# Merging the partial sums of a state-space scan in halves, and other groups multiplied on ScalarE

### Which function is being tuned?

```python
h = tower(token_ids, var_ids)                    # features, layer norm, small MLP: 512 x 192 per sequence
x = layernorm(h)
# attention stage, D = 192 channels, N = 16 states
bc = x @ W_bc; B, C = bc[..., :16], bc[..., 16:]
delta = clamp(rmsnorm(softplus(x @ W_dt @ W_dtp + b_dt)))
half = 0.5 * delta[..., None] * A
A_bar = (1 + half) / (1 - half)
Bx = sqrt(delta)[..., None] * B[:, :, None, :] / (1 - half) * (0.5 * (x + x_prev))[..., None]
all_h = linear_scan(A_bar, Bx)                   # along the 512 tokens, for 192 x 16 rows
y = sum_n C[..., n] * all_h[..., n]
h1 = h + y + D_param * x
# feed-forward stage with quantized weights and activations, 192 -> 768 -> 192
out = h1 + quant(gelu(quant(layernorm(h1)) @ wq1 ...)) @ wq2 ...
```

### Which lines change?

The merge and the wait for it are made in halves of the token blocks (two of four each). Batch 1's skip term moves on GpSimd from group 4 to group 7, behind batch 0's merge. The long product of `w` is written in two operations. ScalarE's groups become 1 and 3 of batch 0 and 0, 2 and 4 of batch 1 (8, 10, 12), so VectorE sums one group more in all. The addition of the bias for batch 0 moves one group later, behind `w`; the quantization, rounding, down matmul and scaling of batch 0 move one tile later.

```diff
--- before.py
+++ after.py
@@ -75,8 +75,8 @@
     TILES = GROUPS * TG
     VR, WR, AR, ER = 3, 4, 6, 6
 
-    BY_ACT = (1, 3, 5, 9, 11, 13)
-    PRODUCTS_AT = (6, 12, 18, 30, 36, 42)
+    BY_ACT = (1, 3, 8, 10, 12)
+    PRODUCTS_AT = (6, 12, 27, 33, 39)
     JOIN = 6
     LO, HI = 0.0001, 10.0
     MID, HALF = (HI + LO) / 2.0, (HI - LO) / 2.0
@@ -347,8 +347,10 @@
 
             b, g = divmod(group, GROUPS)
             slot, of_states = group % WR, bc[b][:, :, 2 * g:2 * g + 2].unsqueeze(3)
-            first = eng.tensor_tensor(w[:, slot, :, 0:2, :], s[b][:, :, 0:P].unsqueeze(2).broadcast_to([P, JB, 2, P]),
-                                      of_states.broadcast_to([P, JB, 2, P]), ALU.mult)
+            for half in range(2):
+                js = slice(half * JB // 2, (half + 1) * JB // 2)
+                first = eng.tensor_tensor(w[:, slot, js, 0:2, :], s[b][:, js, 0:P].unsqueeze(2).broadcast_to([P, JB // 2, 2, P]),
+                                          of_states[:, js].broadcast_to([P, JB // 2, 2, P]), ALU.mult)
             if group == 0:
                 first.then_inc(first_w_ready, 1)
             return eng.tensor_tensor(w[:, slot, :, 2, :].rearrange("p j (a d) -> p j a d", a=2),
@@ -378,7 +380,7 @@
 
         STATISTICS_AT, SHIFT_H1_AT, QUANT_H1_AT, ROUND_H1_AT, XQ_AT = 2, 4, 5, 5, 6
         UP_AT, SCALE_AT = (9, 10, 11, 13, 14, 16), (11, 16)
-        QUANT_AT, ROUND_AT, DOWN_AT, SCALED_AT = (13, 18), (14, 18), (20, 22), 20
+        QUANT_AT, ROUND_AT, DOWN_AT, SCALED_AT = (14, 19), (15, 19), (21, 23), 21
 
 
         FRONT_AT = {("act", -4): (("sum_squares", 1),),
@@ -518,9 +520,12 @@
 
             def merge(b):
 
+                so_far = acc_before(b * GROUPS + JOIN)
                 pool.wait_ge(prod_added, products_before((b + 1) * GROUPS))
-                pool.wait_ge(acc_step, acc_before(b * GROUPS + JOIN))
-                pool.tensor_tensor(skip[b][:, :, :], skip[b][:, :, :], acc[b][:, :, :], ALU.add).then_inc(merged, 1)
+                for half in range(2):
+                    part = slice(half * JB // 2, (half + 1) * JB // 2)
+                    pool.wait_ge(acc_step, so_far - JB * (1 - half))
+                    pool.tensor_tensor(skip[b][:, part, :], skip[b][:, part, :], acc[b][:, part, :], ALU.add).then_inc(merged, 1)
 
             def add_products(group):
 
@@ -558,7 +563,6 @@
                     build_w(1)
                 if group == GROUPS + 1:
                     rstd_of_h1()
-                    add_down_bias(0)
                 if group + 2 < BATCH * GROUPS:
                     build_w(group + 2)
                 if group == 0:
@@ -566,12 +570,14 @@
                     skip_terms(0)
                 if group == 2:
                     scaled_input(1)
-                if group == 4:
+                if group == GROUPS - 1:
                     skip_terms(1)
                 if group - 1 in BY_ACT:
                     add_products(group - 1)
                 if group % GROUPS == JOIN:
                     merge(group // GROUPS)
+                if group == GROUPS + 2:
+                    add_down_bias(0)
                 if group == BATCH * GROUPS - 1:
                     first_result(0)
             pool.wait_ge(acc_step, acc_before(BATCH * GROUPS))
@@ -1089,14 +1095,15 @@
                 if acc_before(group) == acc_before(GROUPS * b):
                     dve.wait_ge(started, JB * (b + 1))
                 dve.wait_ge(eT_ready, 2 * group + half + 1)
-                if g == JOIN:
-                    dve.wait_ge(merged, b + 1)
+                joins = g == JOIN
+                if joins:
+                    dve.wait_ge(merged, 2 * b + half + 1)
                 for nn in range(2):
                     n = N + 2 * g + nn
                     for j in (2 * half, 2 * half + 1):
                         step = acc_before(group) + JB * half + 2 * nn + j % 2
                         after(dve, acc_step, step - 1 if nn else step - JB)
-                        so_far = skip[b] if g == JOIN and nn == 0 else acc[b]
+                        so_far = skip[b] if joins and nn == 0 else acc[b]
                         nc.vector.scalar_tensor_tensor(acc[b][:, j, :], e_ps[:, j, nn * D:(nn + 1) * D],
                                                        bc[b][:, j, n:n + 1], so_far[:, j, :], ALU.mult,
                                                        ALU.add).then_inc(acc_step, 1)
```

### What does the profiler show before the change?

One profiled execution on the slowest core, in us unless ns is written; L12 is line 12 of the kernel. 1 busy time (PEld: TensorE's weight loads), 2 busy tenths in 40 slices (PEclk: granted clock), 3 DMA queues, 4 the chain that ended last, 5 costly groups with the idle time before them and its releaser, 6 DMA issues.

```text
span 193.7 us, 2917 instructions; the slowest of 8 cores (188.6 to 193.7 us)
## 1 busy us (share of the span) xinstructions
PE 153.0 (79%) x1021; PEld 124.3 (64%) x1021; DVE 146.3 (76%) x329; ACT 107.7 (56%) x218; POOL 105.3 (54%) x92
## 2 busy tenths in 40 slices
PE   7299099898999577899829579587995978299992
PEld 5288076556479476789729568475784878286472
DVE  6424177898989999999942399995993983988494
ACT  2010103546999799989363033199699593015860
POOL 4880023311009999399999980699939319113000
PEclk9859759999999999999985978999997899879758
DMA  4677700000000000000000000000000000100102
GB/s 36 106 166 133 130 14 0 0 0 0 3 0 2 0 3 3 0 0 3 0 0 0 0 0 3 0 0 0 5 2 0 0 3 0 41 0 3 41 0 81
DMA packets 5538, 3.78 MB, mean 19 GB/s; under 512 B 2402, under 2 KB 4948, under 8 KB 5524
## 3 DMA queue, kind: packets, MB, share of 16 engines
q1 hardware_dynamic: 4980, 3.56, 9.3%
q0 software_dynamic: 256, 0.03, 0.5%
q10 hardware_dynamic: 288, 0.01, 0.1%
HBM read 2.81 MB, written 0.79 MB: 19 GB/s over the span
## 4 chain that ended last, share of the span: by engine, by line
PE 32%; ACT 20%; POOL 20%; DVE 13%; issue 7%; DMA 7%; DVEq 0%; POOLq 0%
POOL skip L532 7%; PE banks L1196 7%; DVE e L1081 6%; DMA feat<-in_tok_table,tok_sb 6%; ACT abar L726 5%; ACT prod L736 5%; PE banks L1353 4%; PE banks L1330 3%; POOL w L350 3%; POOL feat L452 3%; DVE acc L1100 3%; PE banks L1375 2%; PE banks L1374 2%; POOL w L354 2%; PE banks L1214 2%
## 5 line engine op out<-in xcount | busy, mean ns | idle before, releaser
L1330 PE MATMUL banks<-bidiag,w 128*128 128x129 f32 (+1 forms) x384 | 51.5, 288 | 12.3 <-DVE e L1081 8.4
L1081 DVE TENSOR_TENSOR_SCAN e<-banks,abar 128x512 f32<-128x512 f32 x48 | 56.0, 1205 | 4.5 <-PE banks L1330 4.5
L1330 PEld LDWEIGHTS banks<-bidiag,w 128*128 128x128 f32 x384 | 47.9, 201 | 14.5 <-DVE e L1081 8.5
L350 POOL TENSOR_TENSOR w<-s,bc 128x1024 f32<-128x1024 f32 x15 | 29.6, 1972 | 13.5 <-DVE s L1005 13.5
L1353 PE MATMUL banks<-ident,e 128*128 128x128 f32 x192 | 29.9, 310 | 5.9 <-DVE e L1081 3.8
L726 ACT ACTIVATE abar<-xT_lo,abias_lo 128x512 f32<-128x512 f32 x32 | 22.6, 734 | 21.3 <-DVE e L1081 21.2
L1353 PEld LDWEIGHTS banks<-ident,e 128*128 128x128 f32 x192 | 24.9, 160 | 9.4 <-issue 5.4
L1100 DVE SCALAR_TENSOR_TENSOR acc<-banks,bc,acc 128x192 f32<-128x192 f32 x72 | 24.9, 406 | 6.2 <-PE banks L1353 6.1
L532 POOL TENSOR_TENSOR skip<-skip,prod 128x768 f32<-128x768 f32 x12 | 21.8, 1818 | 13.7 <-ACT prod L736 13.2
L1196 PE MATMUL banks<-up 128*128 128x256 bf16 x120 | 18.0, 298 | 1.4 <-DVE wx_hi L835 1.4
L476 POOL TENSOR_SCALAR rstd<-mv 128x4 f32<-128x4 f32 x5 | 2.0, 401 | 29.7 <-DVE mv L870 29.7
(11 more groups left out here) (217 smaller groups left out, 251.3 us busy)
## 6 DMA issues: line engine op xcount, KB each, us to landing
out_h<-xn SPq DMA_DIRECT2D x4, 192.0 KB, 2.0
w2raw<-in_ffn_w2T SPq DMA_DIRECT2D x1, 576.0 KB
vid_b<-in_var_ids SPq DMA_DIRECT2D x2, 256.0 KB, 5.6
wraw_lo<-in_ffn_w1T SPq DMA_DIRECT2D x1, 384.0 KB, 6.5
aa_row<-in_alpha_a SPq DMA_DIRECT2D x1, 384.0 KB, 8.1
wraw_hi<-in_ffn_w1T SPq DMA_DIRECT2D x1, 192.0 KB, 10.2
feat<-in_tok_table,tok_sb POOLq DMA_INDIRECT x8, 3.9
aw_row<-in_alpha_w SPq DMA_DIRECT2D x1, 96.0 KB
```

Of the source, the lines that this page charges most:

```text
L350: first = eng.tensor_tensor(w[:, slot, :, 0:2, :], s[b][:, :, 0:P].unsqueeze(2).broadcast_to([P, JB, 2, P]), of_states.broadcast_to([P, JB ...
L1081: nc.vector.tensor_tensor_scan(e[:, tile % ER, :], v_ps[:, tile % VR, :], abar[:, tile % AR, :], 0.0, ALU.add, ALU.mult).then_inc(scan_don ...
L1330: last = nc.tensor.matmul(v_ps[:, tile % VR, j * P:j * P + cols], w[:, group % WR, j, r, :], bidiag[:, 0:cols], start=(j == 0), stop=(j == ...
```

### How long did it take before?

| | |
|---|---|
| Measured | 195.16 us median of 3 (192.98 to 197.05) |
| Profiled execution | 195.47 us; its slowest core, shown here, spans 193.7 us |
| Busy, share of the span | TensorE 79%, VectorE 76%, ScalarE 56%, GpSimd 54% |
| Scan on VectorE | 48 of 1205 ns |
| Sum of a group on VectorE | 8 operations of 406 to 407 ns |
| Products of a group on ScalarE | 8 of 431 ns |
| Adding a product or `acc` on GpSimd, 128x768 | about 1.8 us |
| `w` on GpSimd, 128x1024 and 128x512 | 1972 and 1104 ns |

### What happened to the run time?

The kernel now needs 7.4% less time.

The changed kernel takes 179.33 us (median of 4 runs, 178.81 to 182.91), the kernel before 194.39 us (median of 4); the ratio is 0.926, with a 95% interval from 0.916 to 0.936. The forecast was 186.5 us with a range of 183 to 190.5, so the change brings 15.1 us where 8.7 us were expected of the first median.

A forecast was written before the change was run, and what follows sets the result against it. GpSimd was taken to set the pace in batch 0's second half, with VectorE otherwise full. 195.2 less 6.3 (batch 0) and 2.7 (batch 1) gave 186.2, taken as 186.5 us, range 183 to 190.5.

The forecast's parts named there:

- the account of batch 0: Second half of batch 0: the first sum after the merge starts at 103.5 instead of 109.77 us, giving 6.3 us.
- The step: Ahead of batch 0's merge: GpSimd sets the pace, its chain loses 7.4 us; VectorE's 3.3 us of sums partly fill idle time.
- The steps of this sum: Batch 0: w ends at 98.2 and 101.3, merge's second half about 103.3, first sum after it starts at 103.5 us.
- The price of the split: GpSimd in batch 0: splitting four long products gives back about 0.2 us each, two of 1.06 for one of about 1.9.
- Batch 1: forecast 2.5 to 3 us: Batch 1's merge no longer waits for ScalarE's last products, nor TensorE's order with the down matmul (2.35 us): 2.5 to 3 us.
- the danger: Batch 1: earlier products hold ScalarE while batch 0's quantized input and GELUs are due; batch 0's gain used up, 193 us or more.
- The tail: End of the kernel: stays as it was, no gain or loss in the sum.

### Why was the forecast wrong in size?

The direction was right, and so was the account of batch 0. The time fell from 194.39 to 179.33 us, more than a forecast of 186.5 us and a range down to 183 us allowed. The main cause is two separate releases of VectorE, each about half: 6.7 us ahead of batch 0's merge (GpSimd's addition of `acc` into `skip`, for which VectorE waits), where GpSimd had too much in front of it, and 6.4 us in batch 1, between batch 0's statistics and the first sum behind batch 1's merge (5.7 with the stretch behind it). There ScalarE multiplied groups 9, 11 and 13 and now multiplies 8, 10 and 12 (a group is two of a sequence's 16 states; 0 to 7 are batch 0's, 8 to 15 batch 1's). With the groups of batch 1 and batch 0's quantization, rounding, down matmul and scaling put back, that stretch of batch 1 took 43.6 us instead of 37.6 and the kernel 187.01 us; batch 0's stretch did not move. With the groups alone put back it took 43.6 us too.

**Batch 0: forecast 6.3 us, measured 6.7.** The step said that GpSimd sets the pace, that its chain loses a skip term and a round of products (7.4 us), and that VectorE's 3.3 us of new sums fill its idle time. From the first scan to the first sum behind the merge the kernel before took 47.44 us and the changed one 40.71. With group 5 given back to ScalarE and GpSimd the stretch took 43.5 us, with the skip term put back 44.5 us, with the merge whole 41.7 us. The round of 3.7 us given back cost 2.8 us, so about 1 us was slack. The skip term of 3.6 us cost 3.8 us: it also made w late, so VectorE waited 1.90 us for the scan behind it and then 1.78 us for transposes. These stood behind matmuls of w that took TensorE 3.81 us at a granted clock of 0.50, and take 1.95 us at 1.00. The steps of this sum were right, down to a merge whose halves ended just ahead of the sums.

**The price of the split: forecast 0.2 us for each w, measured 0.14.** Two short products take 2.04 us where the long one took 1.90. GpSimd hides it: w in one piece changed no stretch by more than 0.33 us.

**Batch 1: forecast 2.5 to 3 us, measured 5.7 to 6.4.** This term failed. It counted the 2.35 us that VectorE waited behind the down matmul and some idle time at the merge, and left out the waits for the sums of groups 10 and 12, which were larger together: 2.10 and 3.28 us. The waits that it counted fell from 3.8 to 0.4 us, 3.4 us, a little more than it said. The waits that it left out, with a new one, fell from 5.7 to 3.6 us, and these 2.1 us were not in the sum. TensorE's timeline of the kernel before, then ScalarE's, shows why the waits were there (start, length, operation):

```profile
134.16 0.38 PE L1374 MATMUL banks<-xqT,wq_lo 128*128 128x512 bf16 x1 [1.39 <-ACT xqT L742]
147.27 0.39 PE L1374 MATMUL banks<-xqT,wq_lo 128*128 128x512 bf16 x1 [1.99 <-ACT up L746]
147.91 2.82 PE L1353 MATMUL banks<-ident,e 128*128 128x128 f32 x12
160.35 1.16 PE L1415 MATMUL banks<-wq,hq 128*128 128x192 bf16 x12 [1.05 <-ACT hq L770]
...
129.91 2.59 ACT L736 ACTIVATE prod<-banks,bc 128x192 f32<-128x192 f32 x8
142.74 2.58 ACT L736 ACTIVATE prod<-banks,bc 128x192 f32<-128x192 f32 x8
146.40 0.82 ACT L746 ACTIVATE up<-banks,up_bias,up_scale 128x512 f32<-128x512 f32 x1
156.34 2.58 ACT L736 ACTIVATE prod<-banks,bc 128x192 f32<-128x192 f32 x8
```

and of the changed kernel:

```profile
132.49 0.39 PE L1381 MATMUL banks<-xqT,wq_lo 128*128 128x512 bf16 x1 [0.33 <-ACT up L752]
142.85 0.38 PE L1381 MATMUL banks<-xqT,wq_lo 128*128 128x512 bf16 x1
```

In each case a round of products, 2.6 us, stood on ScalarE ahead of a short operation of batch 0's feed-forward stage that TensorE needed. Group 9's products stood ahead of the copies of the turned input (`xqT`), and TensorE waited 1.39 us. Group 11's stood ahead of the fourth GELU, which frees the one PSUM bank that all six up matmuls use in turn; the fifth waited for it for 1.99 us. Group 13's stood ahead of the rounding (`hq`), and the down matmul waited. TensorE works in a fixed order, so the transposes of groups 10 and 12 stood behind the up matmuls, although the products that hold their own banks were done: group 11's ended at 145.3 us and the transposes began at 147.91. VectorE waited for the transposes. One group earlier the products meet none of these: the two waits of TensorE are 0.33 us and none, and VectorE's for the two sums 1.87 and 0.25 us. The last round of products also ends early enough: GpSimd finished adding it at 162.7 us before, 2 us ahead of the sum that needs the merge, and at 148.2 us after, 4.3 us ahead. With the groups alone put back, and all else changed, TensorE waited 1.69 and 1.99 us for the copies and for the GELU, VectorE 2.10 and 3.35 us for the two sums and 3.94 us at the merge, and the stretch took 43.6 us.

The forecast also treated ScalarE's order as the danger, as earlier products would hold up batch 0's GELUs. The opposite happened: one wait of 1.43 us for batch 0's quantized input is new, as the sums of group 8 no longer stand ahead of it on VectorE, and 9.5 us of waits became 3.6. The later tile of batch 0's quantization, rounding, down matmul and scaling gains 1.4 us with the new groups; with the old ones it lost 0.9 us.

**Independence of the halves.** Batch 1's part alone on the kernel before made the ratio 0.983, and its stretch 40.6 us, not 37.6. It lacked the merge in halves (1.0 us), and the new place of batch 0's bias on GpSimd and the split of w: there one VectorE operation took 2.15 us instead of 0.56 because it ran into GpSimd's product of 1.90 us (1.38 us with the bias moved and the product whole). The remaining 0.4 us is the size of one wait for TensorE, 2.27 us there and 1.87 after.

**The tail: forecast unchanged, measured 1.0 us shorter** (19.45 to 18.43 us in the median core). It varies from 18.3 to 20.5 us over cores and kernels with the same instructions in it. In the changed kernel it took 18.4 us on five cores and 19.1 to 19.2 us on three. In the 8 us that begin 6 us behind its start TensorE's granted clock was 0.79 or more on the five and 0.57 to 0.59 on the three; before it was 0.57 to 0.67 on all eight cores, at 19.1 to 20.0 us. So a part of this term goes with the clock. How large a part was not isolated, and with the groups of batch 1 and batch 0's steps put back two cores at a clock of 1.00 still took 19.2 and 19.4 us; that stays open, as does the place of the first scan, 55.2 to 63.3 us over the cores of one execution.

### What carries over to other kernels?

Cut each core's time at events on the busiest engine. Where the totals spread by several us, these stretches mostly agreed within 0.1 us from core to core, so a single profiled execution told apart effects that the total would have hidden. List every wait of that engine in the stretch that a change touches, not the longest alone: two waits of 2.10 and 3.28 us ahead of the merge were more than the ones counted. When an engine in fixed order serves two streams, look for the short operations on which another engine in fixed order will stand (here a copy, a GELU that frees a bank, a rounding), and keep the long ones (here 2.6 us of products) from right in front of them, and off the last place before a join.

### What did the runs show of the hardware?

**A VectorE operation on one SBUF tensor and a constant stands still while GpSimd works.** The quantization over 128x1536 takes 1.02 us when GpSimd is idle (before, at 155.93 us). With only batch 0's quantization, rounding, down matmul and scaling put back one tile, this was seen on VectorE and on GpSimd:

```profile
131.91 2.11 DVE L1121 TENSOR_SCALAR up<-up,cap_up 128x1536 f32<-128x1536 f32 x1
...
129.49 3.71 POOL L537 TENSOR_TENSOR skip<-skip,prod 128x768 f32<-128x768 f32 x2
133.16 2.75 POOL L352 TENSOR_TENSOR w<-s,bc 128x512 f32<-128x512 f32 x2
```

GpSimd's addition ends at about 133.2 us; VectorE's operation ends 0.8 us later, at 134.0, about its own length, and GpSimd's next pair takes 2.75 us instead of 2.04. Each waits for the other's whole operation. The Trainium skill, "SBUF — State Buffer", section "Who interferes with whom", states this as an exclusive lock, for the VectorE modes that use both port pairs, which `tensor_scalar` can enter: whichever issues first has the shared pair for the whole instruction, and the other blocks. With that the trace agrees. It makes the length of a GpSimd operation a price for VectorE when the two meet, 1.6 us for the quantization of batch 0's input above (2.15 us against 0.56). The changed kernel still pays some of it: its two quantizations over 128x1536 take 1.73 and 1.24 us.

**TensorE's granted clock fell behind stalls and then lengthened them.** Windows of the slowest core before, and then of core 7 of the same execution in its 148 to 152 us:

```profile
144.00:148.00 4.00, 2.01 (x12) 1.25 (x12) 2.21 (x2) 3.82 (x9) 2.52 (x2) 0.99 0.00 0
148.00:152.00 4.00, 4.00 (x22) 4.00 (x23) 2.51 (x5) 2.76 (x3) 3.98 (x3) 0.58 0.00 0
...
148.00:152.00 4.00, 3.70 (x29) 2.92 (x28) 4.00 (x8) 3.42 (x4) 1.15 (x2) 1.00 0.00 0
```

Half busy in one window, TensorE has a clock of 0.58 in the next, near the lower of its two levels, 1.2 and 2.4 GHz. Core 7 kept 1.00, waited 2.62 us instead of 3.28 there, and ran the stretch of batch 1 in 42.57 us instead of 44.02. TensorE's stall of 1.99 us stands on core 7 as well, so these rows don't show why it kept its clock. The two runs with batch 1's groups put back repeat the pattern: one core of each kept 1.00 there and took 42.1 us, where the others lost the clock for a time and took 43.5 to 43.6 us, and one that lost it for longer 45.0 us. The changed kernel has 1.00 on its slowest core from 76 to 168 us. So up to 1.4 us of batch 1's gain came by way of the clock on seven of eight cores, along with the stalls that went. The Trainium skill, "TensorE: Matmul & The Clock Gate", section "What's actually happening", has the throttled state as the default that activity releases, which agrees with these rows.
